# A product of a gated delta-rule chunk made on GpSimd, with another order of work inside the chunk

**Profile.** How to read it: one execution, slowest core, us unless ns; L and a number is a source line. 1 busy time by engine, 2 the same in 40 slices (tenths; PEclk the granted TensorE clock), 3 DMA queues, 4 the chain that set the end, 5 groups by cost and what they waited for, 6 DMA issues and landing times.

```text
span 1372.1 us, 27336 instructions
## 1 busy us (share of the span) xinstructions
PE 1193.7 (87%) x9646; PEld 816.9 (60%) x9646; DVE 988.0 (72%) x2629; ACT 941.5 (69%) x2372; POOL 374.8 (27%) x281
## 2 busy tenths in 40 slices
PE   5657899899989898989999998989898998886587
PEld 4334566666656565666666666656666666665444
DVE  4685689657985699558965797569956895566576
ACT  3757777777777777877777877777778767453221
POOL 0002323323333133332332333322332332232100
PEclk9988999999999999999999999999999999997889
DMA  4114010401022100401040103110041004300000
GB/s 140 26 44 86 9 39 9 82 25 40 9 61 49 36 9 12 83 24 39 9 86 21 40 9 77 33 40 9 17 82 17 17 1 78 110 1 1 0 1 31
DMA packets 131110, 51.57 MB, mean 38 GB/s; under 512 B 103296, under 2 KB 123584, under 8 KB 130976
## 3 DMA queue, kind: packets, MB, share of 16 engines
q1 hardware_dynamic: 130976, 49.83, 15.7%
HBM read 35.99 MB, written 13.83 MB: 36 GB/s over the span
## 4 chain that ended last, share of the span: by engine, by line
PE 49%; DVE 26%; ACT 11%; issue 9%; DMA 1%; ACTq 0%; DVEq 0%; POOL 0%
PE p L586 8%; PE l L435 7%; PE gb_ps L509 5%; DVE prod L1009 4%; DVE acc L958 4%; DVE xu L1013 4%; PE p L554 3%; PE o_ps L563 3%; PE tr L446 3%; PE kq_ps L503 3%; PE o_ps L564 3%; DVE r L1034 2%; PE l L533 2%; PE p L571 2%; ACT L735 2%
## 5 line engine op out<-in xcount | busy, mean ns | idle before, releaser
L829 POOL TENSOR_TENSOR rho<-msq,half 128x4 f32<-128x4 f32 x64 | 65.4, 1021 | 777.8 <-DVE msq L1057 777.8
L958 DVE SCALAR_TENSOR_TENSOR acc<-raw,cw,acc 128x1024 f32<-128x1024 f32 x192 | 251.8, 1312 | 7.1 <-ACT acc L679 4.8
L435 PE MATMUL l<-hT,wp 128*128 128x512 f32 x476 | 234.5, 616 | 14.3 <-ACT acc L679 10.6
L435 PEld LDWEIGHTS l<-hT,wp 128*128 128x128 f32 x476 | 88.4, 197 | 87.3 <-issue 79.2
L586 PE MATMUL p<-wo,ogT 128*128 128x256 f32 x512 | 129.0, 395 | 0.8 <-ACT ogT L769 0.8
L509 PE MATMUL gb_ps<-wz,hT 128*128 128x512 f32 x256 | 126.9, 618 | 0.0
L818 POOL TENSOR_TENSOR xt<-xtc,cst 128x512 f32<-128x512 f32 x64 | 120.9, 1888 | 0.0
L1070 DVE TENSOR_TENSOR yacc<-p,yacc 128x256 f32<-128x256 f32 x64 | 27.2, 425 | 116.3 <-PE p L586 115.2
L1009 DVE TENSOR_TENSOR prod<-blk,xu 128x126 f32<-128x126 f32 (+35 forms) x488 | 107.4, 261 | 3.8 <-DMA blk<-nt_scratch 2.7
L678 ACT ACTIVATE raw<-l 128x512 f32<-128x512 f32 x119 | 70.8, 595 | 56.3 <-PE l L435 56.0
L825 POOL TENSOR_TENSOR qe<-kq,qe 128x512 f32<-128x512 f32 x64 | 100.6, 1572 | 21.8 <-ACT qe L735 21.8
(11 more groups left out here) (228 smaller groups left out, 2634.5 us busy)
## 6 DMA issues: line engine op xcount, KB each, us to landing
wp<-wqkvT SPq DMA_DIRECT2D x64, 128.0 KB, 2.2
wz<-wzT SPq DMA_DIRECT2D x8, 512.0 KB, 4.6
nt_scratch<-xtu SPq DMA_DIRECT2D x8, 512.0 KB, 5.0
blk<-nt_scratch SPq DMA_DIRECT2D x8, 512.0 KB, 3.6
wo<-woutT SPq DMA_DIRECT2D x8, 512.0 KB, 3.6
x_scratch<-xu SPq DMA_DIRECT2D x8, 384.0 KB, 4.8
xt_scratch<-xtu SPq DMA_DIRECT2D x8, 384.0 KB, 5.3
xc<-x_scratch SPq DMA_DIRECT2D x8, 384.0 KB, 5.0
```

The costliest lines, as they stand in the source:

```text
L435: m = pe.matmul(proj_bank(a, hf)[:, :], wp[:, kt, t, :], hT[:, kt, hf * 512:hf * 512 + 512], start=(kt == 0), stop=(kt == KT - 1))
L958: dve.scalar_tensor_tensor(out=acc[:, a % 2, :], in0=raw[:, a % 2, k:k + S], scalar=cw[:, col, k:k + 1], in1=acc[:, a % 2, :], op0=ALU.mul ...
```

**Old kernel.**

- median of 3 runs: 1373.21 us
- profiled execution, its time and its span: 1373.97 us, 1372.1 us
- granted TensorE clock, mean: 0.964
- TensorE matmul busy: 1193.7 us (87%)
- VectorE busy: 988.0 us (72%)
- ScalarE busy: 941.5 us (69%)
- GpSimd busy: 374.8 us (27%)
- yd on VectorE: 56 instructions, 67.2 us, mean 1200 ns (683 to 1770)
- chain that ended last, shares: PE 49%, DVE 26%, ACT 11%, issue 9%

**Reference program.**

```python
g = jnp.cumsum(g.reshape(B, H, N, chunk), axis=-1)
decay = jnp.where(low, jnp.exp(jnp.where(low, diff, 0.0)), 0.0)
M = jnp.where(slow, jnp.einsum('bhnik,bhnjk->bhnij', k_beta, k) * decay, 0.0)
Ainv = solve_triangular(eye + M, eye, lower=True)
v_t = Ainv @ v_beta
k_cum = Ainv @ (k_beta * jnp.exp(g)[..., None])

def step(state, x):
    q_i, k_i, v_i, kc_i, g_i, dec_i = x
    attn = jnp.where(low, jnp.einsum('bhik,bhjk->bhij', q_i, k_i) * dec_i, 0.0)
    v_new = v_i - kc_i @ state
    out_i = q_i * jnp.exp(g_i)[..., None] @ state + attn @ v_new
    g_last = g_i[..., -1]
    k_dec = k_i * jnp.exp(g_last[..., None] - g_i)[..., None]
    state = state * jnp.exp(g_last)[..., None, None] + jnp.einsum('bhck,bhcv->bhkv', k_dec, v_new)
    return (state, out_i)
```

**Change tried.** The product yd moves from VectorE's program to GpSimd's, where it is issued after qe and ahead of rho. The start value of its semaphore moves with it. In SLOT, dexp comes after y (it stood ahead of p0), ntd and v0 come after nt (they stood ahead of the mask step), ln after x4 (ahead of it before) and ab after yo (ahead of it before).

```diff
-SLOT = ["J.expand", "C.ks", "J.gate", "A.dexp", "A.p0", "A.dk", "C.og", "A.t0", "C.y", "A.v0", "A.ntd", "J.mask", "J.kq", "C.ot", "C.o", "J.nt",
-        "A.t1", "C.su", "A.tr0", "J.y4", "A.dm", "J.z", "A.va", "A.xt", "A.ln", "J.x4", "A.ab", "C.yo", "A.vb", "J.y5", "A.tr1", "A.t2", "A.qn",
-        "A.p1", "J.x5", "A.silu", "A.dg", "A.vc", "C.rho", "C.fw"]
+SLOT = ["J.expand", "C.ks", "J.gate", "A.p0", "A.dk", "C.og", "A.t0", "C.y", "A.dexp", "J.mask", "J.kq", "C.ot", "C.o", "J.nt", "A.ntd",
+        "A.v0", "A.t1", "C.su", "A.tr0", "J.y4", "A.dm", "J.z", "A.va", "A.xt", "J.x4", "A.ln", "C.yo", "A.ab", "A.vb", "J.y5", "A.tr1", "A.t2",
+        "A.qn", "A.p1", "J.x5", "A.silu", "A.dg", "A.vc", "C.rho", "C.fw"]
...
         @block.gpsimd
...
+                elif name == "y" and c < NC - 1:
+                    pool.wait_ge(y_ready, u + 1)
+                    pool.wait_ge(wdec_done, g)
+                    pool.wait_ge(su_mm, g * 7 + c)
+                    pool.tensor_tensor(yd[:, :, :], y[:, :, :], wdec[:, par, c, :].unsqueeze(2).broadcast_to([P, VG, C]), ALU.mult).then_inc(yd_ready, 1)
...
-                    if name in ("expand", "gate", "rho"):
+                    if name in ("expand", "gate", "y", "rho"):
...
         @block.vector
...
-                elif name == "y" and c < NC - 1:
-                    dve.wait_ge(y_ready, u + 1)
-                    dve.wait_ge(wdec_done, g)
-                    dve.wait_ge(su_mm, g * 7 + c)
-                    dve.tensor_tensor(yd[:, :, :], y[:, :, :], wdec[:, par, c, :].unsqueeze(2).broadcast_to([P, VG, C]), ALU.mult).then_inc(yd_ready, 1)
```

More of the change, by code:

```diff
@@ L793, in _ @@
         def _(pool):
-            seed(pool, (qe_ready, NC), (expanded, 2 * NC), (rho_ready, NC))
+            seed(pool, (yd_ready, 7), (qe_ready, NC), (expanded, 2 * NC), (rho_ready, NC))
             pool.memset(half[:, :], -0.5).then_inc(s_pro["half"], 1)
@@ L864, in norm @@
                     dve.tensor_scalar(xn[:, c, :], src[:, c, :], mv[:, c, 0:1], rstd[:, c:c + 1], ALU.subtract, ALU.mult).then_inc(s_pro["xn"], 1)
-            seed(dve, (conv_done, CT), (nt_ready, NC), (at_ready, NC), (w4_ready, NC), (w5_ready, NC), (r_ready, 7), (yd_ready, 7),
+            seed(dve, (conv_done, CT), (nt_ready, NC), (at_ready, NC), (w4_ready, NC), (w5_ready, NC), (r_ready, 7),
                  (s_ready, 7), (og_ready, NC), (msq_ready, NC), (yo_taken, NC))
@@ L1130, in _ @@
                         products(i)
-                    elif name in ("y4", "y5", "ks", "y", "su", "rho", "og", "yo", "fw"):
+                    elif name in ("y4", "y5", "ks", "su", "rho", "og", "yo", "fw"):
                         chunk_step(name, i)
```

**Predicted.** The prediction took the VectorE-TensorE loop in the inversion slots as the bound. 1373 us plus 40 for late yd minus 14 for the order gave about 1399; it predicted 1398 us, 8 times in 10 between 1372 and 1420.

**Outcome.** Change in run time: +1.6%.

| | before | changed |
|---|---|---|
| median (lowest to highest) | 1373.2 us (1368.18 to 1376.27, 4 runs) | 1394.74 us (1391.89 to 1399.42, 4 runs) |
| ratio to before, 95% interval | | 1.0164 (1.0122 to 1.0205) |
| span of the profiled execution | 1372.1 us | 1393.3 us |
| VectorE busy | 988.0 us | 931.7 us |
| GpSimd busy | 374.8 us | 435.2 us |

The changed kernel is 1.6% slower. VectorE lost 56 us of work and the kernel still took 21 us more.

The account below looks back on a forecast made before the run.

Parts of the forecast that it names:

- The loop between VectorE and TensorE: Inversion slots: VectorE hands r to TensorE, then finishes the inversion; yd off this loop, moving it mostly buys idle time.
- The late yd: Inversion slots: yd on GpSimd ends late, state update waits; 21 times about 1.9 us, 40 us added.
- the upper end of what was foreseen: Inversion slots: VectorE's second acc goes first, yd ends near 820.5, state update starts up to 2.7 us later.
- yd would fit on GpSimd behind qe in the other slots: Slots outside the inversion: GpSimd has room for yd behind qe; no time added for it.
- The order: 14 us removed through ln: Slots c = 1: ln's two table loads (1.28 us each) leave the chain to x4's copies; 2 us in seven groups.
- Later ntd and earlier nt: In the other slots, the later ntd and the earlier nt about cancel; no time counted.
- The sum: Whole kernel: 1373 + 40 - 14, about 1399 us.

**Why the prediction was right, and where its terms were off.**

A slot is one step over a chunk, c its number in a group of heads, and the sums are over the seven groups that prepare a next one, read from the profiled executions. yd is the product that TensorE's state update reads, xt and qe are two other products on GpSimd, acc is VectorE's convolution.

The main cause of the slower kernel is that yd, once on GpSimd, is issued behind xt and qe and so reaches TensorE late: in the slots that hold the inversion TensorE stood idle ahead of the state update for 41.4 us in all, and with yd issued ahead of qe on the same engine that wait was gone and the kernel took 1362.47 us instead of 1394.74. The new order gave about half of that cost back: with the order alone and yd left on VectorE the kernel took 1353.3 us, 19.8 us less than before, and the move of yd on top of it cost 41.4 us.

**The loop between VectorE and TensorE.** The prediction said that yd was not on it before, and that VectorE's saved time would turn into idle time ahead of the output product. Idle time it became, but in another place. The runs that show it have the same order, one with yd on VectorE and one with yd on GpSimd ahead of qe, where TensorE never waits for it. VectorE is busy for 985.4 us in the first and 942.6 in the second, and the second still took 9 us longer. The idle time ahead of yd and of nt, the product that VectorE makes next, was 68.3 us in the first (41.0 and 27.3) and 114.9 in the second, all of it ahead of nt; ahead of the output product it was 128.1 and 132.3. So of the rise from 116.3 to 149.1 us ahead of the output product in the changed kernel, 11.8 us came with the order, 4.2 with the move and 16.8 only with the late yd.

**The late yd: about 21 slots of 1.9 us, 40 us.** The slots c = 3, 4 and 5 grew by 37.3 us. The size is right, but the make-up is not. In c = 4 the wait was 2.2 us, with VectorE's acc taking its turn ahead of yd, as in the upper end of what was foreseen. In c = 5 yd mostly had its turn first and the wait was 1.2 us. In c = 3 the wait was about 1 us and the slot grew by only 0.3, because the order had shortened it: against the kernel with the order alone c = 3 is 0.9 us longer. That yd would fit on GpSimd behind qe in the other slots was wrong for c = 6, where TensorE waited 1.2 us for it in six of seven slots, and for c = 2 with 0.2 us. Part of c = 4 was not foreseen at all: behind the wait TensorE's granted clock fell in five of seven slots, and these took 1.55 us longer than the other two, 8 us in all. yd itself took 1.04 us and not 1.28.

The turns are what the Trainium skill's page "SBUF — State Buffer", section "Who interferes with whom", states: a VectorE instruction with two inputs in SBUF and a GpSimd instruction that reads SBUF exclude each other for a whole instruction. The trace agrees: acc, which takes 1.28 us alone, took 2.16 beside yd in c = 5, and nt, which reads one input from PSUM, took 0.69 us beside qe.

**The order: 14 us removed through ln.** The two table loads of ln on ScalarE were to leave the path to the copies that TensorE waits for, once they are issued behind these (step x4). That was so, but the term was too small. Slots c = 1 lost 23.2 us, and with ln and ab alone moved the kernel took 1350.56 us against 1373.07, 22.5 us less. It was counted as 2 us a group; TensorE's wait for the copies of x4 was 2.38 us, and in four of the seven groups the clock also fell (0.68 in one stretch behind the wait, 0.93 or 0.94 over the slot), where it was full in all seven with ln and ab moved.

**Later ntd and earlier nt, two VectorE products, about cancel.** They did not: c = 2 grew by 7.8 us, c = 6 shrank by 1.6. With the new order and yd left on VectorE the two were +10.0 and -5.2. In c = 2 dexp, the group's exponentials, now runs on ScalarE ahead of the exponentials for at, and ntd no longer fills VectorE's wait for them; which of the two weighs more was not tried.

**The sum.** 40 - 14 = 26 was forecast; +37.3 - 23.2 + 7.8 - 1.6 = +20.3 was read from the slots, and the median moved by 21.5 us. Two of the errors, 9 us too little for ln and 6 us left out in c = 2 and c = 6, went against each other; that the forecast of 1398 us came so near is in part luck.

**The two halves do not add up.** The move of yd in the old order cost 27.7 us and the order alone gained 19.8, 7.9 us together, while the whole change cost 21.5. From the slots: the fall of the clock in c = 4 is there only with both (145.0 us against 137.1 with the move alone); the order's gain of 4.1 us in c = 3 is lost when yd comes late (+2.3 with both, +2.0 with the move alone); the move alone already took 4.8 us from c = 1, most of which the order can't take again (22.7 alone, 23.2 with both); and c = 6 adds 1.5 us.

**What to carry to other kernels.**

An engine that is 27% busy is not free at the moment that counts: before moving work to it, look up in the slot that sets the time what stands ahead in its queue, and when the reader comes. Where the product must go there, put it ahead of work that nobody waits for yet; that alone was worth 32 us here, though the kernel with yd left on VectorE was faster by another 9. A change that mixes a gain and a loss is best taken apart at once: putting two table loads behind the copies that TensorE waits for took 1.7% off the kernel, with nothing else moved but the small step ab.

**What the runs showed of the hardware.**

Equal waits of TensorE had unequal prices. After 2.19 to 2.20 us of idling ahead of the state update the granted clock fell in five of seven slots c = 4 of the changed kernel, and in none of the seven with yd moved to GpSimd in the old order, whose waits were the same. What tells the two apart was not found. Where the clock fell, the four matmuls of z took up to 3.21 us instead of 1.98.

Products with 128x512 outputs had two lengths on GpSimd: yd, with one factor constant along the 128 elements of a head, took 1.04 us, and the expansions and qe, whose factors vary there, 1.27 us when nothing was in their way. The Trainium skill's page "GPSIMD Engine Reference", section "3.1 Elementwise — side-by-side cycle accounting", has a ratio of 1.96 to VectorE for an addition of two fp32 tensors; here yd's 1.04 us against 0.68 us on VectorE is a ratio of 1.5, for shorter rows and with that constant factor.
